# Eight linear-attention blocks: the attention output from the reciprocal of den and a row-scaled Wo, without a V tensor

## What was changed

V = Q KV / (Q Ksum + eps) is written as (KV / Ksum) (1 - eps / den). DVE makes only the two feature maps, the sum KV and the reciprocal. ACT makes `den` as `qf` times -Ksum/eps, minus 1, so that its reciprocal is -eps / (Q Ksum + eps). Pool makes -Ksum/eps, the reciprocal of Ksum (the larger of Ksum and 1e-30), and scales the rows of Wo by KV / Ksum into `wos`. PE multiplies first a stationary of ones and then `rden` by `wos` into one bank, with one `keep_clock` product between them. K's feature map is taken straight from the exponential. `FILL_V0` goes from 5 to 2 and `FILL_V` from 8 to 4.

```diff
 BLOCKS, FF = 8, 512
 FC = FF // 128
 EPS_DEN, EPS_LN1 = 1e-6, 1e-6
+KSUM_MIN = 1e-30
 W_K, W_Q, W_V, W_O, W_F1, W_F2, W1_COLS = 0, 128, 256, 384, 512, 1024, 1536
 P_BV, P_S1, P_B1, P_S2, P_B2, P_F1 = range(6)
 NP1 = 5 + FC
-FILL_V0, FILL_V, FILL_LN = 5, 8, 7
+FILL_V0, FILL_V, FILL_O, FILL_LN = 2, 4, 1, 7
 FILL_FOLD = 2
 FILL_S = [0, 0, 2, 2]
 FILL_BACK, FILL_CTX, FILL_QF, FILL_LF, FILL_DD, FILL_CT, FILL_GN = 3, 5, 1, 4, 9, 1, 5
...
         winmask_h = sb("winmask_h", [128, 128], BF16)
         causal_h = sb("causal_h", [128, 128], BF16)
         ones_row = sb("ones_row", [1, 128])
+        ones_col = sb("ones_col", [128, 1])
         ones_h = sb("ones_h", [1, 128], BF16)
         minus_one = sb("minus_one", [128, 1])
         minus_half = sb("minus_half", [128, 1])
...
         w1 = sb("w1", [128, BLOCKS, W1_COLS])
         xf, x1 = sb("xf", [128, S]), sb("x1", [128, S])
-        ekq, eluf, kqf = (sb(n, [128, 2, S]) for n in ("ekq", "eluf", "kqf"))
+        ekq, kqf = (sb(n, [128, 2, S]) for n in ("ekq", "kqf"))
         kf, qf = kqf[:, 0, :], kqf[:, 1, :]
-        den, rden, vv, junk, act1, yy = (sb(n, [128, S]) for n in ("den", "rden", "vv", "junk", "act1", "yy"))
+        eluf, den, rden, junk, act1, yy = (sb(n, [128, S]) for n in ("eluf", "den", "rden", "junk", "act1", "yy"))
+        wos = sb("wos", [128, D])
+        kneg, kpos, kinv = (sb(n, [128, 1]) for n in ("kneg", "kpos", "kinv"))
         ksum, kvsum = sb("ksum", [128, 1]), sb("kvsum", [128, 1])
         hh = sb("hh", [128, FC, S])
...
                 pe.transpose(ps[4][:, 0:D], xf[:, :], ident).then_inc(sem("res_ps"), 1)
                 row_bias(ps[3][:, 0:D], R_BLOCK + RB * n)
                 fold(n, 0, FILL_V if n else FILL_V0)
-                if n == 0:
-                    pe.wait_ge(sem("w1_in0"), 16)
-                pe.wait_ge(sem("vv_ready"), n + 1)
-                pe.matmul(ps[3][:, 0:D], vv[:, :], w[:, W_O:W_O + D], start=False, stop=True).then_inc(sem("o_ps"), 1)
+                pe.wait_ge(sem("wos_ready"), n + 1)
+                pe.matmul(ps[3][:, 0:D], ones_col[:, 0:1].to_broadcast([128, S]), wos[:, :], start=False, stop=False)
+                keep_clock(FILL_O, 5)
+                pe.wait_ge(sem("rden_ready"), n + 1)
+                pe.matmul(ps[3][:, 0:D], rden[:, :], wos[:, :], start=False, stop=True).then_inc(sem("o_ps"), 1)
                 fold(n, 1, FILL_LN)
                 turn_norm(ln_block(n, 0))
                 row_bias(ps[3][:, 0:D], R_BLOCK + RB * n + D)
...
                 for k in range(2):
                     act.wait_ge(sem("kq_ps"), 2 * n + k + 1)
                     act.activation(ekq[:, k, :], ps[k][:, 0:S], ACT.Exp, bias=minus_one[:, 0:1]).then_inc(sem("ekq_sb"), 1)
+                act.wait_ge(sem("kneg_ready"), n + 1)
+                act.wait_ge(sem("q_ready"), n + 1)
+                act.activation(den[:, :], qf, ACT.Identity, bias=minus_one[:, 0:1], scale=kneg[:, 0:1]).then_inc(sem("den_sb"), 1)
                 act.preload_act_table_set(GELU_TANH_SET)
                 act.wait_ge(sem("o_ps"), n + 1)
                 act.activation(act1[:, :], ps[3][:, 0:D], ACT.Gelu_apprx_tanh).then_inc(sem("act_sb"), 1)
...
                 act.preload_act_table_set(EXP_SET)
                 fetch_fold(n, 2)
-            act.wait_ge(sem("scratch_made"), 2)
+            act.wait_ge(sem("scratch_made"), 3)
             act.preload_act_table_set(EXP_SET)
             act.wait_ge(sem("par_in"), 16)
             for n in range(BLOCKS):
...
             def attn_block(n):
                 p = par1[:, n, :]
-                for k in range(2):
-                    dve.wait_ge(sem("ekq_sb"), 2 * n + k + 1)
-                    e = st.mark(dve.tensor_scalar(eluf[:, k, :], ekq[:, k, :], 1.0, -1.0, ALU.min, ALU.add))
-                st.settle(e - 1)
-                st.mark(dve.scalar_tensor_tensor(out=kf, in0=eluf[:, 0, :], scalar=1.0, in1=ps[0][:, 0:S], op0=ALU.add,
-                                                 op1=ALU.max, accum_out=ksum[:, 0:1]))
-                st.settle(e)
-                q = st.mark(dve.scalar_tensor_tensor(out=qf, in0=eluf[:, 1, :], scalar=1.0, in1=ps[1][:, 0:S], op0=ALU.add,
-                                                     op1=ALU.max))
-                st.settle(q)
-                d = st.mark(dve.tensor_scalar(den[:, :], qf, ksum[:, 0:1], EPS_DEN, ALU.mult, ALU.add))
+                dve.wait_ge(sem("ekq_sb"), 2 * n + 1)
+                dve.scalar_tensor_tensor(out=kf, in0=ekq[:, 0, :], scalar=1.0, in1=ps[0][:, 0:S], op0=ALU.min,
+                                         op1=ALU.max, accum_out=ksum[:, 0:1]).then_inc(sem("ksum_ready"), 1)
+                dve.wait_ge(sem("ekq_sb"), 2 * n + 2)
+                st.mark(dve.tensor_scalar(eluf[:, :], ekq[:, 1, :], 1.0, -1.0, ALU.min, ALU.add))
+                st.settle()
+                dve.scalar_tensor_tensor(out=qf, in0=eluf[:, :], scalar=1.0, in1=ps[1][:, 0:S], op0=ALU.add,
+                                         op1=ALU.max).then_inc(sem("q_ready"), 1)
                 dve.wait_ge(sem("v_ps"), n + 1)
-                st.mark(dve.scalar_tensor_tensor(out=junk[:, :], in0=ps[2][:, 0:S], scalar=p[:, P_BV:P_BV + 1],
-                                                 in1=kf, op0=ALU.add, op1=ALU.mult, accum_out=kvsum[:, 0:1]))
-                st.settle(d)
-                st.mark(dve.reciprocal(rden[:, :], den[:, :]))
-                st.settle()
-                dve.scalar_tensor_tensor(out=vv[:, :], in0=qf, scalar=kvsum[:, 0:1], in1=rden[:, :],
-                                         op0=ALU.mult, op1=ALU.mult).then_inc(sem("vv_ready"), 1)
+                dve.wait_ge(sem("ksum_ready"), n + 1)
+                dve.scalar_tensor_tensor(out=junk[:, :], in0=ps[2][:, 0:S], scalar=p[:, P_BV:P_BV + 1],
+                                         in1=kf, op0=ALU.add, op1=ALU.mult, accum_out=kvsum[:, 0:1])\
+                    .then_inc(sem("kvsum_ready"), 1)
+                dve.wait_ge(sem("den_sb"), n + 1)
+                dve.reciprocal(rden[:, :], den[:, :]).then_inc(sem("rden_ready"), 1)
                 for k in range(2):
                     dve.wait_ge(sem("act_sb"), 2 * n + k + 1)
                     dve.wait_ge(sem("res_ps"), 2 * n + k + 1)
...
                 st.mark(dve.memset(own[:, 8:9], D * eps))
             st.settle()
             dve.memset(minus_one[:, :], -1.0).then_inc(sem("scratch_made"), 1)
+            dve.memset(ones_col[:, :], 1.0).then_inc(sem("scratch_made"), 1)
             dve.memset(ones_row[:, :], 1.0).then_inc(sem("consts_made"), 1)
             dve.memset(ones_h[:, :], 1.0).then_inc(sem("consts_made"), 1)
             dve.wait_ge(sem("x_in"), 16)
...
             pool.memset(minus_half[:, :], -0.5).then_inc(sem("half_made"), 1)
             pool.wait_ge(sem("half_made"), 1)
             norm_rstd(LN_IN)
+            def scale_wo(n):
+                pool.wait_ge(sem("ksum_ready"), n + 1)
+                pool.tensor_scalar(kneg[:, :], ksum[:, :], -1.0 / EPS_DEN, None, ALU.mult).then_inc(sem("kneg_ready"), 1)
+                pool.tensor_scalar(kpos[:, :], ksum[:, :], KSUM_MIN, None, ALU.max).then_inc(sem("kpos_ready"), 1)
+                pool.wait_ge(sem("kpos_ready"), n + 1)
+                pool.tensor_tensor(kinv[:, :], kpos[:, :], minus_one[:, :], ALU.pow).then_inc(sem("kinv_ready"), 1)
+                if n == 0:
+                    pool.wait_ge(sem("w1_in0"), 16)
+                pool.wait_ge(sem("kinv_ready"), n + 1)
+                pool.wait_ge(sem("kvsum_ready"), n + 1)
+                pool.tensor_scalar(wos[:, :], w1[:, n, W_O:W_O + D], kinv[:, 0:1], kvsum[:, 0:1], ALU.mult, ALU.mult)\
+                    .then_inc(sem("wos_ready"), 1)
+            pool.wait_ge(sem("scratch_made"), 3)
             for n in range(BLOCKS):
+                scale_wo(n)
                 norm_rstd(ln_block(n, 0))
                 norm_rstd(ln_block(n, 1))
                 if n == 0:
```

## The program it belongs to

```python
fmap = lambda t: jax.nn.elu(t) + 1.0
for i in range(NUM_BLOCKS):
    residual = x
    Q = fmap(x @ Wq[i] + bq[i])
    K = fmap(x @ Wk[i] + bk[i])
    value = x @ Wv[i] + bv[i]
    KV = jnp.einsum('nsh,nsh->nh', K, value)
    Ksum = jnp.sum(K, axis=1)
    Z = 1.0 / (Q * Ksum[:, None, :] + EPS_ATTN)     # EPS_ATTN = 1e-06
    V = Q * KV[:, None, :] * Z
    attn_out = gelu(V @ Wo[i] + bo[i])
    x = _ln(attn_out + residual, ln1_s[i], ln1_b[i])
    residual = x
    h = gelu(x @ W1[i] + b1[i])
    ff_out = gelu(h @ W2[i] + b2[i])
    x = _ln(ff_out + residual, ln2_s[i], ln2_b[i])
```

## The kernel as it stood

| what | value |
| --- | --- |
| time, median of 3 runs | 311.34 us (311.33 to 312.05) |
| the profiled execution's own time | 311.74 us |
| its span, slowest core (all cores) | 309.9 us (309.0 to 309.9) |
| granted PE clock, mean of each core | 1.0 on seven, 0.994 on one |
| busy PE / DVE / ACT / POOL | 265.0 / 174.8 / 176.3 / 97.6 us |
| chain that ended last | PE 37%, POOL 19%, DVE 18%, ACT 15%, issue 8% |

### One profiled run, no edit

One profiled execution on the slowest core, in us unless ns is written; L12 is line 12 of the kernel. 1 busy time (PEld: TensorE's weight loads), 2 busy tenths in 40 slices (PEclk: granted clock), 3 DMA queues, 4 the chain that ended last, 5 costly groups with the idle time before them and its releaser, 6 DMA issues.

```text
span 309.9 us, 4692 instructions; the slowest of 8 cores (309.0 to 309.9 us)
## 1 busy us (share of the span) xinstructions
PE 265.0 (86%) x1664; PEld 170.1 (55%) x1664; DVE 174.8 (56%) x514; ACT 176.3 (57%) x447; POOL 97.6 (31%) x149
## 2 busy tenths in 40 slices
PE   2998887988879888697999799979988998899886
PEld 1565454655657544244754575566456645754574
DVE  2434535345353335697369737873886388449743
ACT  1242432556757541259556946794588558756862
POOL 1010120101201010395029404920591079008800
PEclk9999999999999999999999999999999999999999
DMA  6999960041252000000041005000600060000000
GB/s 152 297 333 312 307 244 2 1 134 26 112 164 109 1 2 0 0 3 0 1 148 61 0 2 190 16 2 0 207 3 0 0 208 0 0 2 0 2 2 8
DMA packets 4633, 23.65 MB, mean 76 GB/s; under 512 B 897, under 2 KB 1793, under 8 KB 3073
## 3 DMA queue, kind: packets, MB, share of 16 engines
q1 hardware_dynamic: 4610, 23.36, 23.5%
HBM read 23.29 MB, written 0.07 MB: 75 GB/s over the span
## 4 chain that ended last, share of the span: by engine, by line
PE 37%; POOL 19%; DVE 18%; ACT 15%; issue 8%; DMA 1%; SPq 0%; POOLq 0%; DVEq 0%; ACTq 0%
PE ps L240 7%; PE ps L443 6%; POOL inv L936 6%; POOL wf L957 5%; PE ps L299 3%; ACT cc L603 3%; ACT dd L603 3%; PE ps L304 2%; PE ps L407 2%; POOL wf L961 2%; PE ps L234 2%; POOL ln_r L905 2%; ACT L645 2%; POOL inv L946 2%; PE ps L248 2%
## 5 line engine op out<-in xcount | busy, mean ns | idle before, releaser
L240 PE MATMUL ps<-ident_h 128*128 128x512 bf16 x247 | 67.6, 390 | 2.9 <-ACT cc L603 2.2
L905 POOL TENSOR_TENSOR ln_r<-mv,minus_half 128x1 f32<-128x1 f32 x25 | 13.6, 543 | 157.1 <-DVE mv L664 157.1
L936 POOL TENSOR_TENSOR inv<-ss,minus_half 128x4 f32<-128x4 f32 x42 | 42.1, 1018 | 1.0
L240 PEld LDWEIGHTS ps<-ident_h 128*128 128x128 bf16 x247 | 22.1, 102 | 24.2 <-ACT cc L603 3.6
L443 PE MATMUL ps<-pt,w 128*128 128x128 f32 x192 | 25.2, 279 | 0.0
L398 PE MATMUL ps<-wvo,xs 128*128 128x512 f32 x48 | 23.6, 593 | 0.0
L443 PEld LDWEIGHTS ps<-pt,w 128*128 128x128 f32 x192 | 23.2, 191 | 0.3
L818 DVE TENSOR_TENSOR wf<-ps,tabs 128x512 f32<-128x512 f32 x36 | 23.0, 682 | 0.0
L388 PE MATMUL ps<-w,xs 128*128 128x512 f32 x36 | 19.6, 627 | 2.0 <-DVE wf L807 2.0
L699 DVE TENSOR_TENSOR yy<-act,ps 128x128 f32<-128x128 f32 x16 | 4.6, 288 | 28.9 <-ACT act L541 21.2
L840 DVE TENSOR_REDUCE mx<-ps 128x2 f32<-128x256 f32 x48 | 18.0, 418 | 4.9 <-PE ps L429 4.1
(11 more groups left out here) (187 smaller groups left out, 561.4 us busy)
## 6 DMA issues: line engine op xcount, KB each, us to landing
w<-in_w_dram SPq DMA_DIRECT2D x6, 1557.0 KB, 8.1
wf<-in_wf_dram SPq DMA_DIRECT2D x6, 1024.0 KB, 5.2
w<-in_w_dram SPq DMA_DIRECT2D x7, 768.0 KB, 14.0
w<-in_w_dram SPq DMA_DIRECT2D x1, 576.0 KB, 5.3
qks<-in_qk_scale_dram SPq DMA_DIRECT2D x1, 384.0 KB, 19.7
cst<-in_consts_dram SPq DMA_DIRECT2D x1, 320.0 KB, 6.6
w<-in_w_dram SPq DMA_DIRECT2D x1, 192.0 KB, 4.5
tok<-in_x_dram SPq DMA_DIRECT2D x1, 64.0 KB, 1.8
```

The lines of the kernel that those rows point to most:

```text
L240: pe.matmul(ps[bank][:, :].rearrange("p (h t) -> p h t", h=4), ident_h[:, :], ident_h[:, :].unsqueeze(1).to_broadcast([128, 4, 128]), star ...
L905: pool.tensor_tensor(ln_r[:, :], mv[:, 1:2], minus_half[:, :], ALU.pow).then_inc(sem("ln_rstd"), 1)
L936: pool.tensor_tensor(inv3[t][:, h], ss3[t][:, h], minus_half[:, :].to_broadcast([128, 4]), ALU.pow)\
```

## Forecast, written ahead of the run

The prediction took each block as a one-engine-at-a-time chain, with DVE alone on the path after the exponentials. Savings of 3 x 0.4 + 4 x 0.3 = 2.4 us, block 0 nothing, gave 308.9 us, range 307.4 to 310.8.

## Timing with the edit

The edit hardly moved the run time (-0.14%).

| what | before | after |
| --- | --- | --- |
| time, median of 20 runs each on the same chips | 311.63 us | 311.12 us |
| ratio after to before, 95% interval | | 0.9986 (0.9979 to 0.9992) |
| span of the slowest core (all cores) | 309.9 us | 309.3 us (308.0 to 309.3) |
| busy PE / DVE / ACT / POOL | 265.0 / 174.8 / 176.3 / 97.6 us | 267.5 / 169.9 / 179.7 / 109.5 us |
| granted PE clock, mean of each core | 1.0 and one 0.994 | 1.0 and two 0.994 |

The kernel became 0.14% faster, about 0.44 us (0.0014 of 311.63; the medians differ by 0.51 us), where 2.4 us were forecast. In each kernel one run lay far above the others (329 and 332 us); it was a disturbed one and the ratio leaves it out.

What follows compares the result with a forecast made beforehand.

Steps and rivals of the forecast that it cites:

- Pool's side chain: Blocks 1 to 3: starts at 48.5 us in block 3; two small ops, a power and scaling of Wo end near 50.0.
- saving of 0.4 us a block: Block 3, counted for three blocks: rden's product starts near 50.5 us instead of 50.92.
- The blocks with the fold: Blocks 4 to 7: PE busy until 75.89 us, ones product and a fill end near 76.25, saving 0.3 us each.
- ACT's den: On each block's path: an added ACT op, about 0.35 us as one of the exponentials; in block 3 until 49.4.
- Block 0 was put at nothing: Block 0: with PE not yet warm, the change gives no saving there.
- the way to a kernel that is not faster: Fewer fills: clock low longer in block 0 or falling in later gaps, products at double time, 312.8 us; slower 0.09.
- second half of that rival: Gaps after block 0: with fewer fills the granted clock falls and PE's products take double time; slower overall 0.09.
- the V sum: On DVE in each block: the V sum slips into the wait for ACT.
- the table load behind `den`: On ACT: the load follows den and ends near 50.7 us, still ahead of the Gelu near 51.0.

## Looking back

### Why the forecast of 2.4 us faster was wrong

The kernel was forecast at 308.9 us, in a range up to 310.8, and took 311.12 us. The direction was right, the size was not. In the means of eight cores, blocks 1 to 7 became 1.03 us shorter, where 2.4 us were forecast, and block 0 became 0.37 us longer, where nothing was forecast. Besides, the forecast started from 311.34 us, the median of 3 runs, while the kernel before took 311.63 us in the 20 runs beside the new one; that 0.3 us alone is about as much as what the time lies above the range.

**The main cause.** The reciprocal and the tensor V left PE's path, and a chain of four Pool instructions took their place: -Ksum/eps, the clamp of Ksum, its reciprocal as a power, and the scaling of Wo. It is nearly as long as what it replaced. The product with Wo started 3.19 us after the block's first exponential, and now the last product of V starts 3.12 us after it. From K's sum to the scaled Wo, Pool takes 1.74 us (0.24, 0.21, 0.57 and 0.45 us, with 0.27 us between them). Behind it PE runs the ones product and a clock-keeping product, 0.54 us, before it takes up `rden`, done 0.35 us earlier. So a block won 0.17 us from its first exponential to its Gelu (3.71 to 3.54 us): 0.07 us up to the start of the last product, and 0.10 us from there, 0.42 instead of 0.52 us. Of the 0.17 us, 0.08 come from the plainer feature map of K: with this one edit in the kernel before, the stretch is 3.63 us and the kernel has the ratio 0.9984, the same within the noise as the whole change with 0.9986. With Pool's clamp of Ksum left out of the new kernel, 0.3 us less in Pool's chain, the stretch fell to 3.36 us and the ratio to 0.9935.

**The step that failed: Pool's side chain.** The forecast had Pool begin 0.77 us after the first exponential's start, which was right (0.78), and end at 2.27. It ended at 2.52. Its terms were two small ops at 0.23, the power at 0.54 and the scaling at 0.4, added up with nothing between them. That is 1.40 us, rounded up by 0.1 in the forecast; measured were 1.47 us of work (0.24, 0.21, 0.57, 0.45) and 0.27 us between the instructions (0.08, 0.08 and 0.11). The handoffs were counted on the path over ACT and left out on Pool's. So the ones product, forecast 2.3 us after the first exponential's start, came at 2.58. From there to the Gelu the sum came to the measured 0.96 us, but by luck: `rden`'s product started 0.54 us after the ones product and not 0.44, and from it to the Gelu 0.42 us passed and not the 0.52 of the kernel before. Pool's chain took most of the saving of 0.4 us a block. It didn't take all that was missing: with 0.3 us less in Pool's chain a block saves 0.35 us (3.71 to 3.36), as the path over ACT and the reciprocal then ends the wait.

**The blocks with the fold.** The forecast gave blocks 4 to 7 a saving of 0.3 us each, since there PE would come from the fold only 2.56 us after the first exponential (75.89 us in the trace before). Its own terms give less: 75.89 and two times 0.22 us make 76.33 and not 76.25, so 0.2 us, and 2.0 us for the kernel. But the fold wasn't the limit. These blocks won 0.17 us as the others did, and with Pool's clamp left out the ones product of block 5 started 2.39 us after the first exponential instead of 2.58. So it was Pool there too, by 0.19 us; the end that the trace gives for the last product of the fold isn't when the next one can start.

**ACT's den was too short in the sum.** It was taken at 0.35 us from an exponential and took 0.49. "ScalarE: Activation LUTs" of the Trainium skill, in the section "What ACT_TABLE_LOAD costs", puts about 93 ns on each operand that is a [128,1] pointer. The trace agrees, roughly for the second: with no such operand the Gelu takes 0.28 us, with a bias 0.37, and `den` with bias and scale 0.49. The longer `den` cost nothing in the kernel as built, since `rden` was early. Once Pool's clamp or the clock-keeping product between the two products is left out, this path sets the floor of 3.36 us; leaving out both gave 3.36 us too.

**Block 0 was put at nothing and cost 0.37 us** in the mean of the cores (13.26 to 13.63 us). 0.18 us of it is the way from the first exponential to the Gelu, where PE runs at half pace (4.33 to 4.51 us in the mean). Another 0.18 us is the way from there to the next group of Gelus: some cores reach full pace later, and two of them lost 0.6 us. The forecast named this as the way to a kernel that is not faster, but gave it no share of the likeliest case. The number of clock-keeping products bears on it. Call a core late that took over 3.65 us from the Gelu to the next group of Gelus in block 0. With five such products ahead of the first product of V, none of 24 cores was late (three kernels, one profile of eight cores each). With two or three ahead and one between the two products, 10 of 24 were, and with two ahead and none between, 14 of 16. That holds for block 0. Whether more products made the pace double earlier, or only moved the stretch behind the doubling, isn't shown, and neither is why three instead of two still left three cores late. In the later blocks the products kept their pace with four instead of eight, so the forecast's second half of that rival, a pace that falls in later gaps, did not come.

**What held.** Blocks 1 to 7 became shorter, the V sum did hide in DVE's wait for ACT, and the table load behind `den` ended before the Gelu (49.89 plus 1.28 is 51.17, the Gelu started at 51.62).

### What to carry to other kernels

When work moves from one engine to a second path that runs beside it, sum that second path with the same handoffs as the first. A Pool instruction on a 128 x 1 tile is not free because the tile is small: three in a row took 1.29 us here until the next instruction could start, more than the reciprocal of a whole 128 x 128 tile on DVE (0.95 us). Try each part of a compound change alone, as the plainest part may carry as much as the whole. And count clock-keeping products in the first block apart from the later ones.

### What the runs showed of the hardware that was not expected

- Pool left 0.08 us between two small instructions that don't depend on each other (`kneg` to `kpos`), 0.08 us to the power that waits for `kpos`, and 0.11 us to the scaling that waits for the power.
- Pool's power of a 128 x 1 tile took 0.57 us with the exponent -1 and 0.55 us with -0.5, more than its multiplication of a 128 x 128 tile by two scalars (0.45 us). DVE's reciprocal, beside which that multiplication ran, took 0.953 us in every block, as before the change (0.95 us).
- PE ran at half pace, 0.43 us for a product of 512 columns against 0.22 us, while the granted clock read 1.00. The pace of equal products shows it where that column doesn't. When it doubled varied from core to core within one run: in the new kernel the spacing fell from 0.43 us at about 13.6 us on one core (core 2), and on another (core 4) it was still 0.43 us at 15.6 us.
